# Layer 0's attention: where its k stack, its queries and Wo are loaded and split, and in which rows they stand

**Profile.** How to read it: one execution, slowest core, us unless ns; L and a number is a source line. 1 busy time by engine, 2 the same in 40 slices (tenths; PEclk the granted TensorE clock), 3 DMA queues, 4 the chain that set the end, 5 groups by cost and what they waited for, 6 DMA issues and landing times. The chain is left out here.

```text
span 2072.6 us, 28169 instructions
## 1 busy us (share of the span) xinstructions
PE 1768.0 (85%) x8961; PEld 1335.4 (64%) x8961; DVE 1071.3 (52%) x2265; ACT 796.1 (38%) x1735; POOL 625.8 (30%) x614
## 2 busy tenths in 40 slices
PE   5826999998549998589999999999999999999765
PEld 4613444444437776468788778787877877778643
DVE  3414556661465555555455555555545545455554
ACT  3102556655312221254443444444434444344331
POOL 0012111111233332335344344343432443334220
PEclk9955668876869999699999999999999999999978
DMA  3280110200221100300000000000000000000022
GB/s 109 95 106 22 17 17 17 33 1 1 84 61 42 35 27 8 105 26 26 26 21 6 25 21 25 6 25 25 21 5 25 21 31 6 20 10 11 25 89 81
DMA packets 68868, 70.33 MB, mean 34 GB/s; under 512 B 10653, under 2 KB 47137, under 8 KB 68770
## 3 DMA queue, kind: packets, MB, share of 16 engines
q1 hardware_dynamic: 68774, 69.28, 12.6%
HBM read 55.37 MB, written 13.63 MB: 33 GB/s over the span
## 5 line engine op out<-in xcount | busy, mean ns | idle before, releaser
L980 POOL TENSOR_TENSOR a_probs<-a_probs,a_rinv 128x128 f32<-128x128 f32 (+7 forms) x256 | 285.6, 1147 | 636.0 <-DVE a_rinv L1171 636.0
L1189 DVE TENSOR_TENSOR a_pt_l<-bank,a_pt_h 128x256 fp32r<-128x256 f32 (+1 forms) x448 | 222.7, 499 | 415.4 <-ACT a_pt_h L1092 408.8
L1092 ACT ACTIVATE a_pt_h<-bank 128x256 fp32r<-128x256 f32 (+1 forms) x448 | 198.9, 444 | 570.8 <-PE bank L1330 570.4
L614 DVE CUSTOM_DVE_ANT_0 a_junk<-slot,mask 128x128 f32<-128x128 f32 (+7 forms) x256 | 187.4, 756 | 168.7 <-PE slot L643 165.9
L1134 DVE CUSTOM_DVE_ANT_0 a_probs<-slot,mask 128x1024 f32<-128x1024 f32 (+7 forms) x256 | 193.1, 754 | 64.5 <-PE slot L246 59.2
L589 ACT ACTIVATE a_pt<-bank 128x512 f32<-128x512 f32 (+3 forms) x384 | 169.3, 491 | 137.5 <-PE bank L670 134.4
L1330 PE MATMUL bank<-ident,a_probs 128*128 128x128 f32 x1152 | 201.8, 275 | 12.8 <-DVE a_pt_l L1189 7.2
L1054 ACT ACTIVATE a_probs<-a_probs,a_low 128x1024 f32<-128x1024 f32 (+7 forms) x256 | 197.4, 774 | 25.8 <-DVE a_low L1134 25.0
L246 PE MATMUL bank<-a_pt_h,a_vh 128*128 128x256 f32 (+1 forms) x448 | 178.5, 398 | 15.6 <-DVE a_vl L1127 15.6
L643 PE MATMUL slot<-a_k_stack,a_q_stack 48*128 48x512 f32 (+3 forms) x384 | 148.0, 492 | 33.9 <-DMA a_q_stack<-q_parts 25.1
L1330 PEld LDWEIGHTS bank<-ident,a_probs 128*128 128x128 f32 x1152 | 143.2, 141 | 43.3 <-DVE a_pt_l L1189 10.2
(11 more groups left out here) (246 smaller groups left out, 3724.2 us busy)
## 6 DMA issues: line engine op xcount, KB each, us to landing
wq_raw<-in_L_attn_w_q SPq DMA_DIRECT2D x32, 256.0 KB, 2.8
a_wo_raw<-in_L_attn_w_o SPq DMA_DIRECT2D x32, 256.0 KB, 2.8
a_q_stack<-q_parts SPq DMA_DIRECT2D x48, 128.0 KB, 5.0
x_after<-acc SPq DMA_DIRECT2D x6, 1024.0 KB, 4.4
s_x_in<-x_after SPq DMA_DIRECT2D x6, 1024.0 KB, 6.9
f_raw<-in_L_ffn_qweight_gu SPq DMA_DIRECT2D x80, 64.0 KB
a_k_stack<-k_parts SPq DMA_DIRECT2D x6, 448.0 KB, 18.5
f_raw<-in_L_ffn_qweight_down SPq DMA_DIRECT2D x10, 256.0 KB
```

What stands on the lines that cost most here:

```text
L614: dve.tensor_tensor_reduce(junk[n % 2][:, 0:w], core.slots[n % 2][:, 0:w], mask[:, T - w:T], 1.0, 3e38, ALU.add, ALU.min, low[u % 3][:, j, ...
L980: pool.tensor_tensor(block_of(u, b), block_of(u, b), rinv[:, u % NB, b:b + 1].to_broadcast([P, width(u, b)]), ALU.mult).then_inc(norm_done, 1)
L1092: act.activation(pt_h[:, n % 4, c:HALF], tbank[n % 2][:, c:HALF], ACT.Copy).then_inc(pt_hi, 1)
L1189: dve.tensor_tensor(pt_l[:, n % 4, c:HALF], tbank[n % 2][:, c:HALF], pt_h[:, n % 4, c:HALF].bitcast(F32), ALU.subtract).then_inc(pt_lo, 1)
```

**Starting point.**

| | before |
|---|---|
| time, median of 3 | 2076.94 us (2071.53 to 2116.14) |
| profiled execution: its time, its span | 2074.34 us, 2072.6 us |
| TensorE busy, VectorE, ScalarE, GpSimd | 1768.0, 1071.3, 796.1, 625.8 us |
| mean granted clock of TensorE | 0.888 |

**Task.**

```
q = (resid @ Wq).reshape(B, T, 32, 16).transpose(0, 2, 1, 3)
k = (resid @ Wk).reshape(B, T, 8, 16).transpose(0, 2, 1, 3)
v = (resid @ Wv).reshape(B, T, 8, 16).transpose(0, 2, 1, 3)
q = q * cos + _rotate_half(q) * sin
k = k * cos + _rotate_half(k) * sin
qg = q.reshape(B, 8, 4, T, 16)
att = einsum('bhgqd,bhkd->bhgqk', qg, k) / sqrt(16)
att = where(causal, att, -inf)
ctx = einsum('bhgqk,bhkd->bhgqd', softmax(att), v)
out = ctx.reshape(B, 32, T, 16).transpose(0, 2, 1, 3).reshape(B, T, 512) @ Wo
```

**Patch.** The stages' memory is arranged anew: the k stack and the first q stack are allocated ahead of both stages, and are set and loaded in project_layer0, on GpSimd and SyncE, as soon as their chunks are stored. The stack stands once, at rows 0 to 47, with the minima in rows 48 and 49; a q stack holds all four heads of a group, and its rows are set to 0 ahead. From the fourth group on, a load also copies two zero rows over the rows of the minima. GpSimd waits for Wo and splits it ahead of the fifth unit's "P" and not ahead of the first. The ring of exponentials (pt) has 5 tiles and not 7.

```diff
@@ -276,7 +276,7 @@
         pool.wait_ge(step, 4)
 
 
-def project_layer0(core, consts, xh, xl, weights, q_scr, k_scr, v32):
+def project_layer0(core, consts, xh, xl, weights, q_scr, k_scr, v32, k_stack, q_first):
 
 
 
@@ -286,10 +286,10 @@
     raw, cos, sin, NW, SW = weights.raw, weights.cos, weights.sin, weights.NW, weights.SW
     QK = D // P + 1
     with core.stage("p0") as sb:
-        vt = sb("vt", [P, T])
         wh = sb("wh", [P, KT, NW], F32R)
         wl = sb("wl", [P, KT, NW], F32R)
         direct = sb("direct", [P, 2, HALF])
+        vt = direct[:, :, :].rearrange("p h t -> p (h t)")
         swapped = sb("swapped", [P, 2, HALF])
         rot = sb("rot", [P, 2, HALF])
         rh = sb("rh", [P, 2, HALF], F32R)
@@ -303,6 +303,7 @@
         rh_ready, rl_ready = core.sem("p0_rh_ready"), core.sem("p0_rl_ready")
         sent = [core.sem(f"p0_sent{i}") for i in range(2)]
         v_proj, v_set, v_hi = core.sem("p0_v_proj"), core.sem("p0_v_set"), core.sem("p0_v_hi")
+        filled, stacked = core.sem("p0_filled"), core.sem("p0_stacked")
         CH = 2 * QK
 
         chunk = lambda n: ((n // 2 + QK - 1) % QK, n % 2)
@@ -320,8 +321,18 @@
                         out = (q_scr[part, m * P:(m + 1) * P, h * HALF:(h + 1) * HALF] if m < QK - 1
                                else k_scr[part, :, h * HALF:(h + 1) * HALF])
                         sp.dma_start(out, r[:, n % 2, :].bitcast(F32)).then_inc(sent[n % 2], 16)
+                    if n == 1:
+                        for i in range(2):
+                            sp.wait_ge(sent[i], 32)
+                        sp.wait_ge(filled, 2)
+                        load_stack(sp, k_stack, k_scr, 0, KV, (0, 0, 1), stacked)
+                    if n == 3:
+                        for i in range(2):
+                            sp.wait_ge(sent[i], 64)
+                        load_stack(sp, q_first, q_scr, 0, GH, (0, 1, 0), stacked)
                 for i in range(2):
                     sp.wait_ge(sent[i], 32 * (CH // 2))
+                sp.wait_ge(stacked, 96)
 
             @block.scalar
             def _(act):
@@ -349,6 +360,8 @@
                 pool.memset(v32[:, :, :, :], 0.0).then_inc(v_set, 1)
                 pool.wait_ge(v_set, 1)
                 pool.memset(v32[:, :, :, DH0:DH0 + 1], 1.0).then_inc(v_set, 1)
+                pool.memset(k_stack[:, :, :].bitcast(F32), -1.0).then_inc(filled, 1)
+                pool.memset(q_first[:, :, :].bitcast(F32), 0.0).then_inc(filled, 1)
 
             @block.vector
             def _(dve):
@@ -395,6 +408,13 @@
                                  for pr in three(wh[:, k, wc], wl[:, k, wc], xh[:, k, cols], xl[:, k, cols])]
                         mm = products(pe, core.slots[n % 2][:, s * HALF:(s + 1) * HALF], pairs)
                     mm.then_inc(proj, 1)
+
+
+def load_stack(sp, stack, scr, g0, g1, parts, sem):
+
+    for n, part in enumerate(parts):
+        sp.dma_start(stack[n * DH0:(n + 1) * DH0, :, :].bitcast(F32),
+                     scr[part, g0 * DH0:g1 * DH0, :].rearrange("(g i) t -> i g t", i=DH0)).then_inc(sem, 16)
 
 
 def layer0_order():
@@ -441,24 +461,23 @@
     return HALF - P * (kb % 4) if kb // 4 == u % 2 else HALF
 
 
-def attention0(core, consts, acc, v32, q_scr, k_scr, wo):
+def attention0(core, consts, acc, v32, k_stack, q_first, q_scr, wo):
+
+
 
     nc = core.nc
     ident, mask, eps, ones = consts
     UNITS, QUADS, RING, QBUFS = 2 * KV, 12 * KV, 3, 3
     DIMS = 3 * DH0
-    ROWS = DIMS + 2
-    PT = 7
+    PT = 5
     pe_order, act_order, dve_order, pool_order, ring = layer0_order()
     s_index = {it: n for n, it in enumerate(it for it in dve_order if it[0] == "S")}
     quad = {it[1:]: n for n, it in enumerate(it for it in pe_order if it[0] == "PV")}
     diag = {it[1:]: n for n, it in enumerate(it for it in pool_order if it[0] == "D")}
     last_kb = lambda u: 4 * (u % 2) + 3
-    base = lambda j: 64 * (j // 2)
 
     with core.stage("a0") as sb:
-        k_stack = sb("k_stack", [P, KV, T], F32R)
-        q_stack = [sb(f"q_stack{i}", [P, 2, T], F32R) for i in range(QBUFS)]
+        q_stack = [q_first] + [sb(f"q_stack{i}", [P, GH, T], F32R) for i in range(1, QBUFS)]
         pt = [sb(f"pt{i}", [P, GH, HALF]) for i in range(PT)]
         junk = [sb(f"junk{i}", [P, T]) for i in range(2)]
         low = [sb(f"low{i}", [P, GH, 4]) for i in range(3)]
@@ -474,8 +493,7 @@
         pv_bank = core.banks[3]
         ring_bank = lambda it: core.banks[ring[it] % RING]
 
-        ones_set = core.sem("a0_ones_set")
-        k_loaded = [core.sem(f"a0_k_loaded{i}") for i in range(2)]
+        zeros_set = core.sem("a0_zeros_set")
         q_loaded = [core.sem(f"a0_q_loaded{i}") for i in range(QBUFS)]
         m_landed = [core.sem(f"a0_m_landed{i}") for i in range(2)]
         wo_loaded, wo_hi, wo_split = core.sem("a0_wo_loaded"), core.sem("a0_wo_hi"), core.sem("a0_wo_split")
@@ -492,35 +510,25 @@
 
             @block.sync
             def _(sp):
-                def load_k(g0, g1, sem):
-                    for r0 in (0, 64):
-                        for n, part in enumerate((0, 0, 1)):
-                            sp.dma_start(k_stack[r0 + n * DH0:r0 + (n + 1) * DH0, g0:g1, :].bitcast(F32),
-                                         k_scr[part, g0 * DH0:g1 * DH0, :].rearrange("(g i) t -> i g t", i=DH0)).then_inc(sem, 16)
-
                 def load_q(g):
-                    for r0 in (0, 64):
-                        for n, part in enumerate((0, 1, 0)):
-                            d0 = g * GH * DH0 + r0 // 64 * 2 * DH0
-                            sp.dma_start(q_stack[g % QBUFS][r0 + n * DH0:r0 + (n + 1) * DH0, :, :].bitcast(F32),
-                                         q_scr[part, d0:d0 + 2 * DH0, :].rearrange("(j i) t -> i j t", i=DH0)
-                                         ).then_inc(q_loaded[g % QBUFS], 16)
-
-                sp.wait_ge(ones_set, 1)
-                load_k(0, 1, k_loaded[0])
-                load_q(0)
-                load_k(1, KV, k_loaded[1])
-                load_q(1)
-                load_q(2)
+                    buf, sem = q_stack[g % QBUFS], q_loaded[g % QBUFS]
+                    load_stack(sp, buf, q_scr, g * GH, (g + 1) * GH, (0, 1, 0), sem)
+                    if g >= QBUFS:
+                        sp.dma_start(buf[DIMS:DIMS + 2, :, :].bitcast(F32),
+                                     buf[DIMS + 2:DIMS + 4, :, :].bitcast(F32)).then_inc(sem, 16)
+
+                for g in range(1, QBUFS):
+                    sp.wait_ge(zeros_set, g)
+                    load_q(g)
                 sp.dma_start(wo_raw[:, :, :], wo.rearrange("(k p) n -> p k n", p=P)).then_inc(wo_loaded, 16)
                 for u in range(UNITS):
                     g, h = u // 2, u % 2
                     sp.wait_ge(ring_free, ring["M", u] + 1)
                     for j in range(GH):
                         for part in range(2):
-                            row = base(j) + DIMS + part
+                            row = DIMS + part
                             r = (2 * j + part) * 4
-                            sp.dma_start(q_stack[g % QBUFS][row:row + 1, j % 2, h * HALF:(h + 1) * HALF].bitcast(F32)
+                            sp.dma_start(q_stack[g % QBUFS][row:row + 1, j, h * HALF:(h + 1) * HALF].bitcast(F32)
                                          .rearrange("p (b n) -> p b n", n=P),
                                          mrow[u % 2][r:r + 4, :].bitcast(F32)).then_inc(m_landed[u % 2], 16)
                     if h and 1 <= g and g + 2 < KV:
@@ -529,15 +537,17 @@
 
             @block.gpsimd
             def _(pool):
-                pool.memset(k_stack[:, :, :].bitcast(F32), -1.0).then_inc(ones_set, 1)
+                for i in range(1, QBUFS):
+                    pool.memset(q_stack[i][:, :, :].bitcast(F32), 0.0).then_inc(zeros_set, 1)
                 for i in range(2):
                     pool.memset(mm[i][:, :], 0.0).then_inc(mm_zero, 1)
-                pool.wait_ge(wo_loaded, 16)
-                pool.tensor_copy(wo_h[:, :, :], wo_raw[:, :, :]).then_inc(wo_hi, 1)
-                pool.wait_ge(wo_hi, 1)
-                pool.tensor_tensor(wo_l[:, :, :], wo_raw[:, :, :], wo_h[:, :, :].bitcast(F32), ALU.subtract).then_inc(wo_split, 1)
                 for it in pool_order:
                     u = it[1]
+                    if it == ("P", 4):
+                        pool.wait_ge(wo_loaded, 16)
+                        pool.tensor_copy(wo_h[:, :, :], wo_raw[:, :, :]).then_inc(wo_hi, 1)
+                        pool.wait_ge(wo_hi, 1)
+                        pool.tensor_tensor(wo_l[:, :, :], wo_raw[:, :, :], wo_h[:, :, :].bitcast(F32), ALU.subtract).then_inc(wo_split, 1)
                     g, h = u // 2, u % 2
                     if it[0] == "P":
 
@@ -631,17 +641,15 @@
                     g, h = u // 2, u % 2
                     if it[0] == "S":
                         qb, j = it[2], it[3]
-                        n, w, r0 = s_index[it], (qb + 1) * P, base(j)
```

(24 more changed lines are left out.)

**Outcome.** Run time went up by 3.1%.

| | before | after |
|---|---|---|
| time, median | 2095.04 us (4 runs, 2071.53 to 2116.14) | 2145.99 us (4 runs, 2144.93 to 2147.95) |
| profiled execution: its time, its span | 2074.34, 2072.6 us | 2144.93, 2143.2 us |
| mean granted clock of TensorE | 0.888 | 0.847 |
| first to last start of a T matmul | 174.3 to 506.0 us | 125.6 to 577.3 us |

The changed kernel is slower: ratio 1.0314, 95% interval 1.024 to 1.0388.

What follows compares the result with a forecast made beforehand. The start of layer 0's attention was taken as bound by loads, not by an engine. About 44 us saved, less 4 and 4 given back, nets 36: 2077 - 36 = 2041 us, 2016 to 2072 in 8 of 10 cases.

Steps and rivals of the forecast that it cites:

- The start: Start of layer 0's attention: k and first q load under the projection, minima no longer wait for Wo; removes about 44 us.
- The split of Wo: GpSimd in layer 0's attention: the split now precedes the fifth unit's minima and diagonal masks; gives back 4 us.
- All heads in one half of the rows: TensorE in layer 0's attention: heads in opposite halves no longer overlap, but it also waits for other engines; gives back 4 us.
- The slower side: TensorE limits 200 to 510 us, loses a third of its pace: some 100 us more; over 2% slower given 0.07.

**Why the prediction was wrong.**

**The main cause.** The forecast was 2041 us: 44 us gained at the start of the attention, 4 and 4 us given back. The changed kernel took 2146 us. It is slower because its matmuls of scores (S, whose minima are taken, and T, the transposed and shifted ones), all in rows 0 to 49, run one after another at TensorE's lower clock: 0.50 (1.2 GHz) in nearly every stretch of layer 0's attention, against mostly 0.63 to 0.83 before. From the first T matmul to the last it takes 452 us and not 332. With the same instructions over all 128 rows, q zero in the rows added, the clock is 1.00 (2.4 GHz) from 220 to 380 us and the kernel takes 1977 us and not 2146; with the heads back in both halves it takes 2023 to 2079 us.

**Point by point.**

- The start. That k and the first q load during the projection, that the stores of the minima no longer wait for Wo, and that this removes about 44 us: right in mechanism and size. The first T matmul moved from 174.3 to 125.6 us, 48.7 us. With the heads in one half but the loads and the split of Wo as before, the kernel took 2184.1 us, so with the heads in one half these two are worth 38.1 us; the later split of Wo alone is worth 7.0 us (1984.1 against 1977.1 us, at 128 rows).
- The split of Wo ahead of the fifth of the 16 units of work, taken at 4 us: too much for the changed kernel. Its T matmuls take 452 us with the split in their midst and 454 us with the split ahead of them.
- All heads in one half of the rows, taken at 4 us: this is the step that failed. It cost 120 us of attention. The argument was that TensorE also waits for ScalarE and VectorE, so that a slower TensorE would be hidden. But those waits were no slack: TensorE already showed 38.97 of 40 us busy at 0.63, and the matmuls that went through in 40 us rose with the clock (185 at 0.63, 218 at 0.83); in the changed kernel it shows 39.95 of 40 us busy at 0.50, and 150. Its pace was the attention's pace.
- The slower side was named with its mechanism, lost overlap or a clock that stays at 0.5, and priced at 100 us more and about 2130 us, and given a chance of 0.07 of being slower by over 2%. It came to 120 us more and 2146 us. What put it aside was the term of 4 us. The kernel before's trace already showed S and T matmuls from opposite halves starting 0.01 us apart (371.69 and 371.70 us), and no term was worked out from them.

**How much is overlap, how much clock.** In a kernel that put the heads back into both halves and kept the early loads, the clock fell to 0.50 from 260 to 340 us, and 164 matmuls went through in 40 us; the changed kernel has 145 on average from 240 to 440 us (0.50, one stretch 0.54). By that the overlap alone is worth about 13%, some 50 us of the 452, and the clock the other 70 us of the 120. This is an estimate, as the stretches hold different parts of a unit. The two hang together: pairs that overlap put more rows to work at one time. Between these kernels the clock went with the rows at work and not with TensorE's busy time: the changed kernel is busy 39.95 of 40 us at 0.50, the one with 128 rows 38.73 of 40 us at 1.00, and with both halves and 64 rows instead of 48 and 50, where zeros fill the rows added, the clock was up to 0.96 and the kernel took 2009 us.

The Trainium skill, page "TensorE: Matmul & The Clock Gate", section "Part 3: Packing small matmuls", says that matmuls in different row groups run concurrently in the same array; the two starts 0.01 us apart agree. The same page, section "Part 1: The HAM clock gate", says that the clock is set by how busy the array is; these traces show that engine time alone does not tell it, since a TensorE with 39.95 to 40.00 us busy in every 40 us stayed at 0.50 from 200 to 360 us.

**What is open.** Part of the 169 us that 128 rows gave back comes from fewer changes of form, since the transposes of the minima and of the context also use 128 rows. No run separates this from the clock, but the traces bound it: at 0.50 a T matmul of 50 rows starts 0.40 us behind such a transpose (216.32 and 216.72 us in the changed kernel), one of 128 rows 0.13 us behind it (306.20 and 306.33 us in the kernel with T alone over 128 rows). The attention has some 60 changes between transposes and score matmuls; at 0.27 us each that makes 16 us, an estimate, and leaves most of the 169 us to the clock. What sets the clock besides the rows is not shown: with S alone over 128 rows, T matmuls of 50 rows at the end of the attention ran at 0.90, where the changed kernel's ran at 0.50, and with 48 and 50 rows in both halves it was 0.50 in one stretch and 0.84 in another. Nor is it shown whether rows count by degrees: 48 and 50, 64, 96 and 128 rows in one matmul took 2146, 2136, 1983 and 1977 us, nearly a step, while 64 rows in each of two halves took 2009 us.

**What to carry to other kernels.**

Where TensorE sets the pace and its matmuls contract few rows, look at the granted clock of that stretch before taking away rows or overlap: stacks moved from two halves into one cost 113 us here (2184 against about 2071 us, although the loads were halved), and zeros that filled the array's rows brought 169 us at no cost of their own. Fill all kinds of matmul that alternate, or none, since mixtures of 48-row or 50-row and 128-row matmuls took 2142 us at best and 2199 us, no less than the 2146 us without filling. Small stores that open a stage go ahead of bulk loads in the queue: moving 1.8 MB of loads behind them was worth 6 us, and 1971 us is the fastest version found.

**What the runs showed of the hardware that was not expected.**

- With rows of zeros added the granted clock was higher: 0.50 with matmuls over 48 and 50 rows, 1.00 from 220 to 380 us over 128 rows of which 78 or more hold nothing but zeros in q; with zeros in the upper half of k too it was 1.00 as well (1976 us). The rows are not all: T matmuls of 50 rows ran at 0.90 at the end of the attention with S alone over 128 rows.
- More rows cost a matmul nothing: at 1.2 GHz neighbours of 512 columns start 0.43 us apart over 48 and 50 rows and over 128.
- Neighbouring matmuls over 48 and over 128 rows do not pipeline: starts are 0.73 us apart at 512 columns and 1.2 GHz, against 0.43 us for matmuls of one form.
